# An expert stage that works through a list of 109 tiles formed on the chip, with weights loaded per tile and fp32 products on row and column halves

## The chip, the cores and the metric

The kernel runs on one core of a Trainium2 chip. The metric is the device time of one execution in microseconds; the median of three runs of the kernel before is 3006.93 us. Engines are named PE (TensorE, the matrix engine), DVE (VectorE), ACT (ScalarE), POOL (GpSimd) and SP (SyncE, which here only issues transfers).

## The reference, cut to what matters

The model embeds 16 images (a gated 3x3 convolution, 3136 tokens each) and 16 texts (77 tokens, a six-layer transformer), joins them to 16 x 3213 = 51408 tokens of 64 channels, runs linear attention over every sequence, and then a mixture of experts with one expert per token and a fixed capacity. Only this last part is touched by the change. In outline:

```python
B, L, D, F, E = ..., 64, 256, 8          # 51408 tokens, D = 64, F = 256, 8 experts
p = softmax(rmsnorm(h) @ gate_w + gate_b)  # one expert per token: the largest p
cap = ceil(1.25 * tokens / E)              # 8033; later tokens of an expert are dropped
y = relu(x @ w1[e] + b1[e]) @ w2[e] + b2[e]   # for the tokens kept
out = h + clip(y * p)                      # a dropped token keeps h
```

All products are of fp32 accuracy.

## The kernel before, in words

**Stages.** Stage 1 (to about 1200 us) runs the convolutions and, beside them, the text layers. Stage 2 (to 2280 us) runs attention over 16 batches in a software pipeline; DVE forms the gate, the expert and the place of each token in it, SP stores `h + attention` to `out`, and POOL scatters the rows (64 channels, a shift, a scale, the probability and the token's number: RW = 68 floats) into a DRAM buffer `slots_scratch`, 27 indirect DMAs per batch (L1222). The buffer has eight experts x 16 tiles x 504 places, cleared with zeros in stage 1 (L444).

**Stage 3, the expert stage** (from 2280 us), works through all 8 x 16 = 128 tiles of 504 places in order. A tile that no token fell into is worked like the others; its rows carry the number 0, which becomes an index beyond the end, so that the scatter drops it. Per tile t, with buffers q = t % 4:

- SP loads the tile into R[q] (`load_r`, L518) once `e_o` says that DVE is done with the tile four before (L535). Weights W1E, W2E, B1E and B2E are loaded once per expert, two sets (`load_w`, L512 to L515).
- ACT normalises in four operations, R to RX (`normalise`, L1154). DVE splits RX into an upper and a lower part, side by side in 128 columns (L1698, L1701), so that fp32r products give fp32 accuracy; it splits W1 per expert (L1689 to L1693).
- PE (`slot`, L929) turns RX in four transposes (L952); ACT copies to XE; PE multiplies with W1H and W1L, four products of 128x504 (L938); ACT adds the bias and takes ReLU into HE, twice 504 columns; PE multiplies with W2E, two fp32 products of 504 columns (L959); ACT adds the bias into YTS (64x504); PE turns it back in four transposes (L946).
- DVE (`slot`, L1706 to L1726) computes the indices IDX[q], scales, cleans and clips in seven operations of 126x256 and adds h into OE[q]. Before it writes IDX[q] it waits on `e_sc` until the scatter of the tile four before has landed (L1712).
- POOL waits for `e_o` and issues four indirect scatters, 126 rows each, from OE[q] to `out` (L1251).

Each engine runs its slots in program order: in slot t PE does the first product of tile t-1, the turn back of t-2, the turn of t and the second product of t-1. ACT does YTS of t-2, HE of t-1, XE of t and the normalisation of t+1; DVE does the split of t and the end of t-2. `all_tiles` (L392) unrolls the first four slots of each expert and loops over the rest. Almost all ACT operations carry line L969, and all products L561, since helpers record them.

## Time and profile before

| | |
|---|---|
| median of 3 runs | 3006.93 us (3003.34 to 3008.89) |
| the profiled execution | 2997.54 us, its span 2995.7 us |
| busy, share of the span | PE 82%, DVE 72%, ACT 58%, POOL 45% |
| instructions | 53662 |

The page gives busy time per engine and the chain of work that ended last. The trace behind it can be asked by stretch of time; "idle before, releaser" is the time in which an engine stood still just before a group and what ended it. "Issue" there means that the engine waited for nothing that the profile shows.

### The profile page before, as it was taken

The numbers are of one execution on the slowest core, as the hardware profiler recorded it, in microseconds if no ns is written. First come the engines' busy times: TensorE is split into PE (matmuls) and PEld (weight loads), VectorE is DVE, ScalarE is ACT, GpSimd is POOL, SyncE is SP. The second block draws the span as 40 slices with busy tenths as digits, with TensorE's granted clock in tenths as the row PEclk, the third lists the DMA queues.
The fourth block names the chain that finished last, engine by engine and source line by source line (L and its number), as shares of the span: only waits on it lengthen the run. The fifth ranks groups of instructions, "written<-read, shape, count | busy, mean of one in ns | idle before, by whom it ended". The sixth has DMA issues, their size and how long they took to land.

```text
span 2995.7 us, 53662 instructions
## 1 busy us (share of the span) xinstructions
PE 2451.0 (82%) x18343; PEld 1677.7 (56%) x18343; DVE 2151.7 (72%) x4971; ACT 1739.1 (58%) x4186; POOL 1340.1 (45%) x1203
## 2 busy tenths in 40 slices
PE   4999999999999998488888888888704877787784
PEld 3666666666666666366666666676602333333332
DVE  4666776667766666578888888888633877777775
ACT  2555555555555555266776676667614776676764
POOL 1000110001100010004777777777785777777777
PEclk9999999999999999687888888788757999899988
DMA  2322322223232232001112112111111111111110
GB/s 63 94 77 77 90 78 84 78 77 93 74 86 76 80 89 61 28 26 39 38 42 58 35 32 47 38 30 27 28 22 26 33 41 52 41 40 39 52 27 15
DMA packets 200477, 159.67 MB, mean 53 GB/s; under 512 B 104804, under 2 KB 178603, under 8 KB 200252
## 3 DMA queue, kind: packets, MB, share of 16 engines
q1 hardware_dynamic: 162939, 140.06, 17.0%
q0 software_dynamic: 37312, 16.67, 3.0%
q8 instruction: 135, 2.21, 0.3%
q14 instruction: 91, 0.74, 0.1%
HBM read 96.13 MB, written 74.37 MB: 57 GB/s over the span
## 4 chain that ended last, share of the span: by engine, by line
PE 24%; issue 23%; POOL 20%; DVE 20%; ACT 7%; DMA 4%; POOLq 1%; SPq 0%; DVEq 0%; ACTq 0%
PE PS L561 20%; POOL slots_scratch L1222 15%; DVE TS L1305 5%; POOL out L1251 4%; DMA out<-OE,IDX 4%; ACT S L969 3%; PE PS L629 2%; ACT PR L969 2%; DVE SB_ L1332 2%; DVE mx L1331 2%; DVE SB_ L1329 2%; PE PS L608 1%; ACT L969 1%; DVE QT L1725 1%; DVE QT L1722 1%
## 5 line engine op out<-in xcount | busy, mean ns | idle before, releaser
L1251 POOL DMA_INDIRECT out<-OE,IDX x512 | 536.7, 1048 | 175.1 <-issue 138.7
L1222 POOL DMA_INDIRECT slots_scratch<-ROW,SLOT x432 | 535.4, 1239 | 129.5 <-issue 129.5
L969 ACT ACTIVATE S<-PS,b2c 128x448 f32<-128x448 f32 (+1 forms) x560 | 316.9, 629 | 140.9 <-PE PS L561 140.9
L1305 DVE SCALAR_TENSOR_TENSOR TS<-S,PA 128x448 f32<-128x448 f32 x448 | 274.3, 633 | 105.8 <-ACT S L969 96.2
L561 PE MATMUL PS<-WQ,XNT 64*119 64x128 f32 x2592 | 297.8, 337 | 19.2
L1209 POOL COPY XB<-XNt 77x128 f32<-77x128 f32 x96 | 30.2, 314 | 599.4 <-PE PS L561 500.7
L561 PE MATMUL PS<-H,w2c 64*128 64x224 f32 x2240 | 287.3, 385 | 0.0
L561 PEld LDWEIGHTS PS<-WQ,XNT 64*119 64x119 f32 x2592 | 220.6, 214 | 106.3 <-PE PS L561 70.6
L561 PE MATMUL PS<-HE,W2E 128*64 128x504 f32 x512 | 275.9, 667 | 0.4 <-ACT HE L969 0.4
L1196 POOL TENSOR_TENSOR strs<-st,halfneg 77x8 f32<-77x8 f32 (+1 forms) x25 | 42.1, 1685 | 482.7 <-DVE st L1278 482.7
L561 PE MATMUL PS<-TS,w3c 128*64 128x224 f32 x2240 | 232.5, 354 | 0.0
L969 ACT ACTIVATE RX<-R 126x64 f32<-126x64 f32 x516 | 184.8, 431 | 75.1 <-DMA R<-slots_scratch 73.6
L952 PE MATMUL PS<-ident,RX 126*128 126x126 f32 x512 | 86.8, 296 | 172.3 <-DVE RX L1701 172.2
L561 PE MATMUL PS<-PA,w1c 128*64 128x224 f32 x1792 | 219.1, 366 | 2.5 <-DVE XS L1374 1.8
L561 PEld LDWEIGHTS PS<-H,w2c 64*128 64x128 f32 x2240 | 202.1, 194 | 30.0 <-ACT S L969 3.7
L1404 DVE TENSOR_TENSOR KX<-XT,hmask 128x308 f32<-128x308 f32 x96 | 46.6, 486 | 223.5 <-ACT XT L969 223.5
L561 PEld LDWEIGHTS PS<-TS,w3c 128*64 128x64 f32 x2240 | 160.1, 137 | 56.1 <-issue 5.4
L969 ACT ACTIVATE SQ<-ROW,ms 119x64 f32<-119x64 f32 x432 | 143.5, 335 | 71.0 <-DVE ms L1671 71.0
L969 ACT ACTIVATE HE<-PS,B1E 128x504 f32<-128x504 f32 x256 | 160.2, 677 | 34.3 <-PE PS L561 31.0
L561 PEld LDWEIGHTS PS<-PA,w1c 128*64 128x64 f32 x1792 | 120.7, 139 | 88.9 <-issue 50.1
L1230 POOL TENSOR_TENSOR rr<-vv,halfneg 119x27 f32<-119x27 f32 x16 | 74.7, 4672 | 195.6 <-DVE vv L1648 195.6
L952 PEld LDWEIGHTS PS<-ident,RX 126*128 126x128 f32 x512 | 57.4, 149 | 185.8 <-issue 127.0
(227 smaller groups left out, 5598.1 us busy)
## 6 DMA issues: line engine op xcount, KB each, us to landing
PA<-in_x_pad SPq DMA_DIRECT2D x224, 145.0 KB, 2.9
PB<-in_x_pad SPq DMA_DIRECT2D x224, 116.0 KB, 2.8
R<-slots_scratch SPq DMA_DIRECT2D x129, 133.9 KB
slots_scratch<-zeros SPq DMA_DIRECT2D x96, 178.5 KB, 2.7
X<-h_scratch SPq DMA_DIRECT2D x16, 803.2 KB
out<-ROW SPq DMA_DIRECT2D x16, 803.2 KB
h_scratch<-OT SPq DMA_DIRECT2D x112, 112.0 KB, 1.9
out<-OE,IDX POOLq DMA_INDIRECT x512
```

Of the source, the lines that this page charges most:

```text
L561: return nc.tensor.matmul(o, w, r, start=start, stop=stop)
L629: last = nc.tensor.transpose(PS[0:SEQ, 6 + s, o:o + SEQ], PR[:, s, o:o + SEQ], ident[0:SEQ, 0:SEQ])
L952: last = nc.tensor.transpose(PS[:, q % 2, SP_ * k4:SP_ * k4 + SP_], RX[q % 2][:, k4, :, :].rearrange("p a c -> p (a c)"), ident[0:SP_, 0:SP_])
L969: return nc.scalar.activation(o, i, f, **kw)
L1222: gp.indirect_dma_start(out=slots_d[:, :], out_offset=bass.IndirectOffsetOnAxis(ap=SLOT[par][:, j:j + 1], axis=0), in_=ROW[par][:, j, :], ...
L1230: gp.tensor_tensor(rr2[:, :], vv2[:, :], halfneg[0:CP, 0:CH], ALU.pow).then_inc(z["p_pow"], 1)
L1251: gp.indirect_dma_start(out=out_rows, out_offset=bass.IndirectOffsetOnAxis(ap=IDX[q][:, k4:k4 + 1], axis=0), in_=OE[q][:, k4, :], in_offse ...
L1305: ve.scalar_tensor_tensor(TS[0:m, c, :].rearrange("p (r w) -> p r w", w=HW), S[0:m, c, :].rearrange("p (r w) -> p r w", w=HW), 1.0, views( ...
L1329: ch.after(ve.tensor_tensor(SB_[:, :, :], PS[0:SEQ, 6:8, 0:HALFS], bias_t[:, :, :], ALU.add))
L1331: ch.after(ve.reduce_max(mx[:, :], s3, AX))
L1332: ve.tensor_tensor(s3, s3, bc(mx[:, :].unsqueeze(2), [SEQ, HEADS, SEQ]), ALU.subtract).then_inc(z["soft_sub"], 1)
L1404: ve.tensor_tensor(KX[:, :, :], bc(XT[:, :].unsqueeze(1), [P, HEADS // 2, SEQ]), bc(hmask[:, :].unsqueeze(2), [P, HEADS // 2, SEQ]), ALU.m ...
```

## The change

The expert stage works through a list of 109 tiles. No routing can fill more than LIVE = (51408 + 8 x 503) // 504 = 109 tiles of 504 places. After the last routing step, PE sums the experts' counts, DVE compares them with the first places of all 128 tiles, counts the used ones, appends the unused ones and picks for each place of the list its tile (17 small operations); SP stores the list to DRAM (`used_scratch`) and reads each entry into a register before it issues that tile's load. As the expert of a tile isn't known when the program is built, the weights of all experts are packed in DRAM at the start of the kernel (five copies issued by SP; 128 rows of 1548 bytes for each expert), and each tile loads its own into WE[q], beside R[q] and on the same semaphore. The split of x and W1 goes; instead a transpose turns two of a tile's four groups of 126 rows at once, with the channels of one on partitions 0 to 63 and of the other on 64 to 127, so that two transposes do for a tile, and both products are plain fp32: the first in pairs on row halves, the second in pairs on column halves, 252 columns each. HE keeps 2 x 504 columns per partition; XE and YTS become 128x252. PLACE, a list of partition numbers, is one more constant.

```diff
+PAIR = 2 * SP_
+LIVE = (TOK + E * (ST - 1)) // ST
+WHOLE = (LIVE - 1) // 4 * 4
+WPK = FF + 2 * C + 3
...
+    experts_d = nc.dram_tensor("experts_scratch", (E, P, WPK), F32, kind="Internal").ap()
+    used_d = nc.dram_tensor("used_scratch", (CP, 1), I32, kind="Internal").ap()
...
-        RX = [sb(f"RX{i}", [SP_, 4, 2, C]) for i in range(2)]
-        XE = [sb(f"XE{i}", [P, ST]) for i in range(2)]
-        HE = [sb(f"HE{i}", [P, 2, ST]) for i in range(2)]
+        RX = [sb(f"RX{i}", [SP_, 4, C]) for i in range(2)]
+        XE = [sb(f"XE{i}", [P, PAIR]) for i in range(2)]
+        HE = [sb(f"HE{i}", [P, 2, 2, PAIR]) for i in range(2)]
...
+        WE = [sb(f"WE{i}", [P, WPK]) for i in range(4)]
+        YTS = sb("YTS", [P, PAIR])
...
-            expert(0, 0, 0)
-            expert(1, 1, 0)
-            with eng.Fori(1, E // 2) as h:
-                for ep in range(2):
-                    expert(2 * h + ep, ep, h)
-            for q in range(2):
-                slot(E * TILES_E + q, q, 0, E // 2, new=True, live=False)
+            for q in range(4):
+                slot(q, q)
+            with eng.Fori(1, WHOLE // 4) as k:
                 for q in range(4):
+                    slot(k * 4 + q, q)
+            for t in range(WHOLE, LIVE + 2):
+                slot(t, t % 4, live=t < LIVE)
 
         def rounds_of(t, q):
-            return 4 * (t - q) + 16
+            return 8 * (t - q) + 32
...
             load_tile(0, 0, 0)
             load_tile(1, 1, 0)
+            W2_AT, B1_AT, B2_AT = FF, FF + 2 * C, FF + 2 * C + 2
+            sp.dma_start(experts_d[:, :, 0:FF], ew1).then_inc(z["wpk"], 16)
+            sp.dma_start(experts_d[:, :, W2_AT:B1_AT], ew2.rearrange("e p f c -> e p (f c)")).then_inc(z["wpk"], 16)
+            sp.dma_start(experts_d[:, :, B1_AT:B2_AT], eb1).then_inc(z["wpk"], 16)
+            for half in range(2):
+                sp.dma_start(experts_d[:, C * half:C * half + C, B2_AT:WPK], eb2, allow_slow_non_contiguous=True).then_inc(z["wpk"], 16)
...
+            def load_r(i, q):
+                tile = sp.value_load(used_d[bass.ds(i, 1), 0:1], min_val=0, max_val=E * TILES_E - 1)
+                e = tile // TILES_E
+                if not isinstance(i, int) or i >= 4:
+                    sp.wait_ge(z["e_o"], i - 3)
                 sp.dma_start(R[q][:, :, :].rearrange("p j c -> p (j c)"),
-                             slots_f[bass.ds(t * (ST * RW), ST * RW)].rearrange("(p f) -> p f", p=SP_)
+                             slots_f[bass.ds(tile * (ST * RW), ST * RW)].rearrange("(p f) -> p f", p=SP_)
                              ).then_inc(e_in[q], 16)
+                sp.dma_start(WE[q][:, :], experts_d[e]).then_inc(e_in[q], 16)
+
+            sp.wait_ge(z["wpk"], 80)
+            sp.wait_ge(z["u_out"], 1)
+            sp.dma_start(used_d[:, :], TILEI[:, :]).then_inc(z["u_st"], 16)
+            sp.wait_ge(z["u_st"], 16)
             for par in range(2):
                 sp.wait_ge(scat[par], 16 * CH * (NB // 2) + 16)
             for q in range(4):
                 load_r(q, q)
...
                     for f in range(2):
-                        for n, w1 in enumerate((W1H, W1L)):
-                            last = mm(PS[:, 2 + 2 * (1 - q % 2) + f, 0:ST], parts(w1[w][:, P * f:P * f + P]),
-                                      parts(XE[1 - q % 2][:, :]), start=(n == 0), stop=(n == 1))
+                        for a in range(2):
+                            rows = slice(C * a, C * a + C)
+                            last = mm(PS[:, 2 + 2 * (1 - q % 2) + a, 256 * f:256 * f + PAIR], w[rows, P * f:P * f + P],
+                                      XE[1 - q % 2][rows, :])
...
-                    for k4 in range(4):
-                        last = nc.tensor.transpose(PS[:, q % 2, SP_ * k4:SP_ * k4 + SP_],
-                                                   RX[q % 2][:, k4, :, :].rearrange("p a c -> p (a c)"),
+                    for p in range(2):
+                        last = nc.tensor.transpose(PS[:, q % 2, SP_ * p:SP_ * p + SP_],
+                                                   RX[q % 2][:, 2 * p:2 * p + 2, :].rearrange("p a c -> p (a c)"),
                                                    ident[0:SP_, 0:SP_])
...
                     for f in range(2):
-                        pe.wait_ge(z["e_h"], 2 * t - 1 + f)
-                        last = mm(PS[0:C, 6, 0:ST], W2E[w][:, f, :], HE[1 - q % 2][:, f, :], start=(f == 0),
-                                  stop=(f == 1))
+                        wait_first(z["e_h"], 2 * t - 1 + f)
+                        for a in range(2):
+                            last = mm(PS[C * a:C * a + C, 6, 0:PAIR], w[:, FF + C * f:FF + C * f + C],
+                                      HE[1 - q % 2][:, f, a, :], start=(f == 0), stop=(f == 1))
...
+            pe.wait_ge(z["u_count"], 1)
+            mm(PS[0:CP, T2, 0:E], ONES[0:CP, :], CR[:, :]).then_inc(z["u_mm"], 1)
             all_tiles(pe, slot)
...
+            for n in range(TILES_E):
+                gp.memset(STARTS[:, :, n:n + 1], float(ST * n))
...
-            with pool.Fori(0, E * TILES_E // 4) as k:
+            with pool.Fori(0, WHOLE // 4) as k:
                 for q in range(4):
+                    scatter_out(k * 4 + q, q)
+            for t in range(WHOLE, LIVE):
+                scatter_out(t, t % 4)
...
+            dve.wait_ge(z["u_mm"], 1)
+            ud.after(ve.tensor_tensor(USED[:, :].rearrange("p (e n) -> p e n", e=E),
+                                      bc(PS[0:CP, T2, 0:E].unsqueeze(2), [CP, E, TILES_E]), STARTS[:, :, :], ALU.is_gt))
+            ud.after(ve.tensor_tensor_scan(COUNT[:, :], PICK[:, :], USED[:, :], 0.0, ALU.mult, ALU.add))
...
+            ve.tensor_scalar(TILEI[:, :], TILE[:, :], -1.0, None, ALU.add).then_inc(z["u_out"], 1)
...
-                    ve.tensor_scalar(WU[:, 0:FF].bitcast(I32), W1E[ep][:, :].bitcast(I32), UPPER, None,
-                                     ALU.bitwise_and).then_inc(z["e_wu"], 1)
-                    dve.wait_ge(z["e_wu"], e + 1)
-                    ve.tensor_tensor(parts(W1L[ep][:, :]), W1E[ep][:, :], WU[:, 0:FF], ALU.subtract)
-                    ve.tensor_copy(parts(W1H[ep][:, :]), WU[:, 0:FF]).then_inc(z["e_wp"], 1)
-                if live:
-
-                    x = RX[q % 2]
-                    dve.wait_ge(z["e_x"], t + 1)
-                    ve.tensor_scalar(x[:, :, 0, :].bitcast(I32), x[:, :, 1, :].bitcast(I32), UPPER, None,
-                                     ALU.bitwise_and).then_inc(z["e_xu"], 1)
-                    dve.wait_ge(z["e_xu"], t + 1)
-                    ve.tensor_tensor(x[:, :, 1, :], x[:, :, 1, :], x[:, :, 0, :], ALU.subtract
-                                     ).then_inc(z["e_xp"], 1)
```

## Rows read from the trace of the kernel before

**Rows 1.** The page: busy time, share of the span, instructions.
```profile
PE 2451.0 (82%) x18343; PEld 1677.7 (56%) x18343; DVE 2151.7 (72%) x4971; ACT 1739.1 (58%) x4186; POOL 1340.1 (45%) x1203
```

**Rows 2.** Table by stretch: us, busy per engine, clock, DMA share, GB/s.
```profile
2298.68:2991.14 692.46, 539.43 (x2008) 247.50 (x2006) 522.80 (x1664) 476.44 (x1002) 536.69 (x512) 0.91 0.15 38
2280.75:2298.68 17.93, 12.43 (x42) 6.35 (x43) 6.44 (x23) 11.49 (x27) 0.00 (x0) 0.70 0.11 32
```

**Rows 3.** Groups of POOL, 2298 us on: busy, mean ns, idle before.
```profile
L1251 POOL DMA_INDIRECT out<-OE,IDX x512 | 536.7, 1048 | 175.1 <-issue 138.7 <-DVE OE L1726 36.4
```

**Rows 4.** Timeline, start of the expert stage: start us, duration us.
```profile
2280.75 26.27 SPq L518 DMA_DIRECT2D R<-slots_scratch  x7
2282.97 1.43 ACT L969 ACTIVATE RX<-R 126x64 f32<-126x64 f32 x4 [52.69 <-DMA R<-slots_scratch]
...
2297.30 0.43 DVE L1726 TENSOR_TENSOR OE<-QT,R 126x256 f32<-126x256 f32 x1
2298.68 0.98 POOL L1251 DMA_INDIRECT out<-OE,IDX  x1 [19.29 <-DVE OE L1726]
...
2301.62 0.42 DVE L1726 TENSOR_TENSOR OE<-QT,R 126x256 f32<-126x256 f32 x1
```

**Rows 5.** The waits, 2300 to 2980 us: us in total, times, longest.
```profile
DVE IDX L1713 <- DMA out<-OE,IDX: 87.9, 89, 1.9
...
SPq L518 <- DVE OE L1726: 564.8, 124, 8.0
```

**Rows 6.** The timeline at the end of the expert stage, POOL and DVE.
```profile
2971.70 0.98 POOL L1251 DMA_INDIRECT out<-OE,IDX  x1 [0.31 <-issue]
...
2972.51 0.30 DVE L1721 TENSOR_SCALAR QT<-QT 126x256 f32<-126x256 f32 x1
...
2972.99 1.13 POOL L1251 DMA_INDIRECT out<-OE,IDX  x1 [0.30 <-issue]
2973.30 0.42 DVE L1724 TENSOR_TENSOR QT<-QT 126x256 f32<-126x256 f32 x1
2973.88 0.45 DVE L1725 COPY_PREDICATED QT<-QT 126x256 f32<-126x256 int32 x1 [0.15 <-DVE QT L1724]
2974.36 0.43 DVE L1726 TENSOR_TENSOR OE<-QT,R 126x256 f32<-126x256 f32 x1
...
2990.16 0.98 POOL L1251 DMA_INDIRECT out<-OE,IDX  x1 [0.30 <-issue]
```

**Rows 7.** The groups of DVE, and one of ACT, in the expert stage.
```profile
L1701 DVE TENSOR_TENSOR RX<-RX 126x256 f32<-126x256 f32 x124 | 54.7, 441 | 4.3
...
L1698 DVE TENSOR_SCALAR RX<-RX 126x256 int32<-126x256 int32 x124 | 36.9, 298 | 2.8 <-issue 1.5 <-ACT RX L969 0.7
...
L969 ACT ACTIVATE HE<-PS,B1E 128x504 f32<-128x504 f32 x251 | 157.2, 677 | 32.6 <-PE PS L561 29.3
```

**Rows 8.** Timeline of PE: stage 1's pairs, early and later; the second product.
```profile
49.83 4.24 PE L561 MATMUL PS<-H,w2c 64*128 64x224 f32 x20
...
60.15 1.03 PE L561 MATMUL PS<-H,w2c 64*128 64x224 f32 x8
...
2628.88 1.91 PE L561 MATMUL PS<-HE,W2E 128*64 128x504 f32 x4
```

**Rows 9.** The page: DMA issues, KB each, median us to landing.
```profile
PA<-in_x_pad SPq DMA_DIRECT2D x224, 145.0 KB, 2.9
```

**Rows 10.** Timeline after the last routing: DVE's last step, POOL's last scatter.
```profile
2235.31 0.22 DVE L1642 TENSOR_TENSOR SLOT<-gs 119x27 int32<-119x27 f32 x1
...
2278.32 1.08 POOL L1222 DMA_INDIRECT slots_scratch<-ROW,SLOT  x1 [0.30 <-issue]
```

**Rows 11.** Timeline at the kernel's start: next image loads, PE's product.
```profile
55.75 0.47 SPq L429 DMA_DIRECT2D PA<-in_x_pad  x1
...
64.67 1.36 PE L561 MATMUL PS<-PA,w1c 128*64 128x224 f32 x12
```

**Rows 12.** DMA queues, first 25 us: packets, MB, share of 16 engines.
```profile
q1 hardware_dynamic: 4771, 3.13, 47.9%
```

More of the change, by code:

```diff
@@ L74 @@
 assert CLEARS * P * 357 == SLOTS * RW
+assert LIVE <= CP
 def early_fusion(nc, x_pad, x_txt, pos_ids, tw1, tb1, tw2, tb2, tw3, tb3, emb, iw, pw, ln1w, ln1b, ln2w, ln2b,
@@ L105, in early_fusion @@
         WQ = sb("WQ", [P, QW + 2 * HID])
-        WU = sb("WU", [P, FF])
         G2 = sb("G2", [P, 2, E])
@@ L1157, in normalise, with slot @@
                 for k4 in range(4):
-                    last = fn(RX[q % 2][:, k4, 1, :], R[q][:, k4, 0:C], ACT.Identity, bias=R[q][:, k4, C:C + 1],
+                    last = fn(RX[q % 2][:, k4, :], R[q][:, k4, 0:C], ACT.Identity, bias=R[q][:, k4, C:C + 1],
                               scale=R[q][:, k4, C + 1:C + 2])
                 last.then_inc(z["e_x"], 1)
-            def slot(t, q, ep, h, new=False, live=True):
+            def slot(t, q, live=True):
                 if exists(t, 2):
@@ L1245, in _, with scatter_out @@
             pool.wait_ge(z["o_st"], 16 * NB + 16)
[L1246 to L1254 removed]
+            def scatter_out(t, q):
+                pool.wait_ge(z["e_o"], t + 1)
+                if not isinstance(t, int):
+                    pool.sem_inc(z["passed_pool"], 1)
+                for k4 in range(4):
+                    gp.indirect_dma_start(out=out_rows,
+                                          out_offset=bass.IndirectOffsetOnAxis(ap=IDX[q][:, k4:k4 + 1], axis=0),
+                                          in_=OE[q][:, k4, :], in_offset=None, bounds_check=TOK - 1,
+                                          oob_is_err=False).then_inc(e_sc[q], 16)
+            with pool.Fori(0, WHOLE // 4) as k:
+                for q in range(4):
+                    scatter_out(k * 4 + q, q)
+            for t in range(WHOLE, LIVE):
+                scatter_out(t, t % 4)
         @block.vector
@@ L1678, in _ @@
             all_batches(dve, batch, halves=True)
+            ud = Chain(dve, z["ud"], 0)
+            tiles = E * TILES_E
+            ud.after(ve.tensor_scalar(NUMBER[:, :], STARTS[:, :, :].rearrange("p e n -> p (e n)"), 0.0, 1.0, ALU.mult, ALU.add))
+            ve.tensor_copy(PICK[:, :], NUMBER[:, :])
+            ud.after(ve.memset(FREE_[:, :], 0.0))
+            ud.after(ve.tensor_tensor_scan(NUMBER[:, :], PICK[:, :], PICK[:, :], 0.0, ALU.mult, ALU.add))
+            dve.wait_ge(z["u_mm"], 1)
@@ new lines, in _ @@
+            ud.after(ve.tensor_tensor(USED[:, :].rearrange("p (e n) -> p e n", e=E),
+                                      bc(PS[0:CP, T2, 0:E].unsqueeze(2), [CP, E, TILES_E]), STARTS[:, :, :], ALU.is_gt))
+            ud.after(ve.tensor_tensor_scan(COUNT[:, :], PICK[:, :], USED[:, :], 0.0, ALU.mult, ALU.add))
+            ud.after(ve.tensor_scalar(FREE_[:, :], COUNT[:, :], -1.0, COUNT[:, tiles - 1:tiles], ALU.mult, ALU.add))
+            ud.after(ve.tensor_tensor(FREE_[:, :], FREE_[:, :], NUMBER[:, :], ALU.add))
@@ new lines, in _ @@
+            ud.after(ve.tensor_tensor(COUNT[:, :], COUNT[:, :], FREE_[:, :], ALU.subtract))
+            ud.after(ve.tensor_tensor(COUNT[:, :], COUNT[:, :], USED[:, :], ALU.mult))
+            ud.after(ve.tensor_tensor(COUNT[:, :], COUNT[:, :], FREE_[:, :], ALU.add))
+            ud.after(ve.tensor_scalar(COUNT[:, :], COUNT[:, :], -1.0, PLACE[:, 0:1], ALU.add, ALU.is_equal))
+            ud.after(ve.tensor_tensor(PICK[:, :], COUNT[:, :], NUMBER[:, :], ALU.mult))
+            ud.after(ve.reduce_sum(TILE[:, :], PICK[:, :], AX))
@@ L1703, in slot @@
+            def slot(t, q, live=True):
                 if not exists(t, 2):
```

109 lines of the change are left out of this document (36 added, 73 removed).

## Prediction

> **What bounds the kernel now.** The kernel has three stages, and the change lies in the last, so I read the profile from the end. The page's busy shares [rows 1] point the wrong way: POOL, with 45%, has the lowest share. The table by stage, from the first scatter of an expert tile to the end of the last (692.46 us), has all four engines busy for 69 to 78% of it [rows 2]: no engine looks full. The groups of that stretch decide it [rows 3]: POOL runs 512 indirect scatters of 1.048 us, and of its 175.1 us idle, 138.7 are "issue" (it waits for nothing) and 36.4 stand against DVE's OE. Of these, 19.3 are the one wait for the first tile [rows 4]. The other 155.8 us over 511 gaps are 0.305 us each, which is the gap seen between any two scatters, whoever is named. So POOL is never short of work: 4 x (1.048 + 0.305) = 5.41 us per tile, and 128 tiles x 5.41 = 692.5 us, the whole stretch. The waits agree: DVE stands 87.9 us before writing IDX, because the scatter that last read this buffer hasn't landed [rows 5]. DVE is ahead by the ring of four buffers and is held by POOL. At the end DVE writes its last OE at 2974.79 and POOL still drains its queue until 2991.14 [rows 6]. Hence the stage costs one thing: tiles x POOL time per tile. What is won on PE, ACT or DVE is worth nothing by itself.
>
> **Fewer tiles.** POOL issues four scatters for every tile, used or empty, and the number of tiles falls from 128 to 109 (LIVE = (51408 + 8 x 503) // 504). 19 x 5.41 = 102.8 us go. This is the main term. The four scatters of a tile are unchanged.
>
> **POOL time per scatter.** Alone, with DVE idle, a scatter takes 0.98 us (the last row of [rows 6]); the mean of 1.048 has 0.063 us more, 0.25 us per tile, and the long ones stand beside a dense run of DVE work. The change takes L1698 and L1701 from DVE: 0.298 + 0.441 = 0.74 us [rows 7] of the 522.80 / 128 = 4.08 us that DVE is busy per tile [rows 2], 18%. If the excess falls with DVE's busy time, 0.045 us per tile go, 109 x 0.045 = 4.9 us. The bounds: no excess left, 109 x 0.25 = 27 us gained; the excess doubled, because the remaining operations sit closer together or because the weight loads disturb POOL, 27 us lost. I take the 5 us gain, since the rows tie the excess to DVE.
>
> The scatters that grew show which operations matter [rows 6]: the one at 2971.70 kept its 0.98 us beside a TENSOR_SCALAR (L1721), and that at 2972.99 grew to 1.13 us beside a TENSOR_TENSOR and a COPY_PREDICATED. The Trainium skill, "SBUF — State Buffer", Who interferes with whom, says that tensor_scalar and copies in their two-port modes lock GpSimd out for the whole operation, and that an operation with two SBUF inputs holds up only a GpSimd instruction that reads SBUF. By the first half, one of three wide tensor_scalars (L1698) goes and a third of the excess with it, 9 us instead of 5; the two scatters above speak against that half and fit the second, by which L1701, one of six such operations, takes 4.5 us along.
>
> **TensorE, not on the path.** Per tile, four fp32r products of 504 columns become four fp32 products of 64 rows x 252 columns, in pairs on row halves; two fp32 products of 504 columns become four of 252, in pairs on column halves. Pairs of this shape run in stage 1: eight records (four products) of 64x224 take 1.03 us [rows 8], so x 252/224 = 1.16 us for either product. The second takes 1.91 us now. If pairs didn't overlap, it would be twice this. At the lower clock, 20 records take 4.24 us [rows 8], so eight of 252 columns 1.91 us. Transposes go from eight to four. PE's chain in a slot is then at most 1.91 (up) + 0.68 (the first ReLU; HE stays at 2 x 504 elements) + 1.91 (down) = 4.5 us even at the lower clock, under 5.4. Cost nothing; its cover is POOL.
>
> **ScalarE and VectorE, not on the path.** XE and YTS are halved in length, HE and the four normalisations stay; ACT has 476.44 / 128 = 3.7 us of work per tile now [rows 2], less after. DVE goes from 4.08 to 3.3 us. While POOL's queue is still empty, one OE follows the other in 4.32 us (2297.30 to 2301.62 [rows 4]), so even today the other engines can run at 4.3 us per tile; they only get faster, and POOL can't be starved by them.
>
> **Weights with every tile.** SP now issues two loads for each tile: R and 387 x 4 x 128 bytes = 198 KB of weights, and ACT and PE wait for both. Of what bounds this from above there is no row with two such loads; the nearest are R itself, 2.2 us from issue to the first normalisation [rows 4], and loads of 145 KB with 2.9 us [rows 9]. I take 3 to 3.5 us for both. Does it matter? A buffer must be back within four tile times, 4 x 5.37 = 21.5 us. The very first tile, on cold engines, took from its load (2280.75) to its OE (2297.73) 17.0 us [rows 4]. Adding 1.3 us of landing gives 18.3, before the gains above (0.74 on DVE, some 0.2 on XE, about 0.8 in the second product) are taken off. It stays under 21.5. Cost nothing while POOL paces; the slack is 3 us or more.
>
> **The register read.** SP reads the tile's number from DRAM, ahead of the wait for e_o, so this runs while SP would wait anyway (SP waits 564.8 us in 124 waits for DVE's OE [rows 5]). Queued behind it is only the next pair of loads. No row has a read of DRAM into a register. From below it is 0.05 us, as register operations; from above I take a whole load's 2.2 us [rows 4]. With two issues of some 0.35 us SP needs at most 3 us of 5.4. So it costs nothing per tile, and up to 2.2 us once, before the first load. The Trainium skill, "DMA: Bandwidth & Descriptors", Latency and other measured facts, gives about 0.6 us as the floor of a tensor_load; by it the one exposed read would cost 0.6 us, and no run here shows it yet.
>
> **The list.** One product, seventeen small DVE operations of at most 0.44 us (they have 128 elements; 256-wide ones take that [rows 7]), and a store: some 7.5 + 3 us after DVE's last routing step at 2235.31. POOL issues the last slot scatters until 2279.40 [rows 10], so 44 us cover 10.5. Cost nothing; if that cover were gone, 10 us.
>
> **Fill.** First load to first scatter is 17.93 us [rows 2]. Register read + up to 2.2, weight landing + 1.3, DVE, XE, YTS and product gains about -2. I take + 1, with bounds -2 and + 4.
>
> **Start.** SP issues five packing copies behind the first x loads, within some 30 us of the start; POOL issues sixteen small memsets while it waits for the first layer norm. The next x loads are issued from 55.75 on and the product that reads them starts at 64.67 [rows 11]. The copies are some 5100 short packets; 4771 packets of the constants and first images took 47.9% of 16 engines x 25 us [rows 12], 40 ns each. 5100 x 40 ns over 16 engines are 13 us, over 8 (the outer dimension is 8) 26 us: done by 56, before anything else wants the queue. At twice that price they end near 82 and hold the third image tile for up to 20 us, which TensorE doesn't make up. I take 1.
>
> **Sum** on the profiled execution of 2997.5 us (span 2995.7): - 102.8 - 4.9 + 1 + 1 = - 105.7, giving 2891.8. The median of the runs is 3006.9, 9.4 above; by it the forecast is 3006.9 - 105.7 = 2901.
>
> **Rivals.** (A) *SP becomes the bound.* Register read, address arithmetic and two issues stand in series on one queue. It decides only from 5.4 us per tile, and makes the kernel slower from 692.5 / 109 = 6.35 us on, that is from a read of 5.6 us. At 7 us per tile: 109 x 7 = 763, + 70, so 3077. For it: nothing in the trace bounds such a read. Against: a whole load of 134 KB takes 2.2. Chance 0.06. (B) *TensorE becomes the bound at the lower clock.* Its busy share falls, and the granted clock, 0.91 here [rows 2], with it; if in addition the halves run one after the other, the slot's chain is 3.8 + 0.68 + 3.8 = 8.3 us, 905 us, time 3220. It needs both; stage 1 shows the pairs overlap. Chance 0.02. (C) *POOL's scatters get dearer* beside loads that more than double the bytes: 0.15 us each more, 0.6 per tile, + 65 us, so 2966. Against: nothing ties the long scatters to loads. Chance 0.07; beyond 0.24 us each, nothing is won (0.02). (D) *The start costs 10 to 20 us more*: 2911 to 2921; 0.08. (E) *The change doesn't drop tiles*: LIVE is fixed at build time for loops of all engines, and can't fail. 0. (F) *POOL's excess goes away*: 2901 - 22 = 2879. Chance 0.05. Forecast: 0.70.
>
> **Range and chances.** 2878 (F) to 2932 (excess doubled, or D): it leaves out most of C, A and B. A measurement of this kernel can tell about 0.2% (6 us) from no change. Faster by more: forecast, F, D, and C: 0.90. Within 0.2%: 0.02. Slower: A and B, 0.08.
>
> **What would show it.** Right: 436 scatters at 1.03 to 1.05 us with gaps of 0.305; an expert stretch of some 585 us; DVE still waiting for scatters before IDX; PE pairs with eight records in about 1.2 us. Stages 1 and 2 unchanged, and the first slot scatters where they were. Wrong: POOL waiting for DVE's OE in every tile, ACT waiting for R or WE for over 0.5 us per tile (A), PE at 1.2 GHz with ACT's HE waiting (B), scatters above 1.1 us (C), the first tiles of stage 1 later than 65 us (D).

## The result, and the profile after

| | before | after |
|---|---|---|
| median of the runs | 3006.6 us (3003.3 to 3008.9, 4 runs) | 2904.9 us (2898.8 to 2906.8, 4 runs) |
| profiled execution, time | 2997.5 us | 2898.8 us |
| its span | 2995.7 us | 2896.7 us |
| expert stage, first scatter to end of the last | 692.5 us | 591.2 us |

The ratio of after to before is 0.965, 95% interval 0.963 to 0.967: 102 us faster. The forecast was 2901 us.

The busy times of the profile's page, beside [rows 1]: every engine works less, and POOL has the lowest share still.

```profile
PE 2292.6 (79%) x18477; PEld 1637.2 (57%) x18477; DVE 1997.6 (69%) x4497; ACT 1602.2 (55%) x4030; POOL 1266.0 (44%) x1143
```

The table by stretch for the stage and for its fill, with the columns of [rows 2]:

```profile
2299.64:2892.00 592.36, 378.07 (x2124) 204.19 (x2120) 367.20 (x1184) 340.67 (x844) 458.63 (x436) 0.82 0.28 73
2283.43:2299.64 16.21, 10.20 (x60) 5.49 (x60) 4.36 (x16) 10.92 (x28) 0.00 (x1) 0.70 0.31 84
```

POOL was busy for 77.5% of the stage and still is. DVE fell from 75 to 62%, ACT from 69 to 58%, PE from 78 to 64%: all three now have visibly more room than POOL. Bytes per us have nearly doubled (38 to 73 GB/s), and POOL's gaps are as they were. PE's granted clock fell with its work, from 0.91 to 0.82.

The groups of instructions in the stage, one per engine that matters (columns as in [rows 3] and [rows 7]):

```profile
L1252 POOL DMA_INDIRECT out<-OE,IDX x436 | 458.6, 1052 | 151.4 <-issue 117.0 <-DVE OE L1739 34.3
L558 PE MATMUL PS<-HE,WE 128*64 128x252 f32 x872 | 162.5, 491 | 1.4 <-ACT HE L968 1.1
L968 ACT ACTIVATE RX<-R 126x64 f32<-126x64 f32 x431 | 154.6, 429 | 212.5 <-DMA WE<-experts_scratch 212.5
```

The first row answers [rows 3]. There are 436 scatters = 4 x 109. Of the 151.4 us idle before them, 18.8 is the wait for the first tile; the other 132.6 over 435 gaps are 0.305 us each, as before. So POOL still is never short of work, and a tile costs it 4 x (1.052 + 0.305) = 5.43 us. The name DVE beside 34.3 us is, but for those 18.8 us, not a wait for DVE: the other 51 gaps are as long as the ones called issue.

The waits from 2300 to 2860 us, and then SP's own over the whole span (us in total, times, longest), beside [rows 5]:

```profile
ACT RX L968 <- DMA WE<-experts_scratch: 212.5, 104, 3.3
DVE IDX L1726 <- DMA out<-OE,IDX: 154.7, 91, 2.7
...
PE PS L943 <- ACT YTS L968: 100.0, 48, 3.7
```

```profile
SPq L525 <- DVE OE L1739: 180.9, 104, 4.9
```

DVE's wait for a landed scatter has grown from 87.9 to 154.7 us: DVE is further ahead of POOL. But there is a second large wait that was not there, ACT for the weights, 212.5 us or 2.0 per tile. Before, ACT's wait for R was 20.9 us in all from 2300 to 2980 us. On its own it looks like the new bound. It isn't (POOL's row), but the experiments ask how far off it is.

### The profile page after: what moved, and what is told of

Its sections match the earlier page's. It is cut to its first block, busy times and chain, and to the rows that moved or that the text cites. A ratio compares the mean times of both kernels' runs of the same rounds, so it can differ in the third digit from the quotient of the medians.

```text
span 2896.7 us, 53875 instructions
## 1 busy us (share of the span) xinstructions
PE 2292.6 (79%) x18477; PEld 1637.2 (57%) x18477; DVE 1997.6 (69%) x4497; ACT 1602.2 (55%) x4030; POOL 1266.0 (44%) x1143
## 4 chain that ended last, share of the span: by engine, by line
PE 25%; issue 23%; POOL 21%; DVE 19%; ACT 7%; DMA 4%; POOLq 1%; DVEq 0%; SPq 0%; ACTq 0%
PE PS L558 20%; POOL slots_scratch L1222 16%; DVE TS L1312 5%; POOL out L1252 4%; DMA out<-OE,IDX 3%; ACT S L968 3%; PE PS L626 3%; ACT PR L968 2%; DVE SB_ L1339 2%; DVE mx L1338 2%; DVE SB_ L1336 2%; PE PS L605 1%; ACT L968 1%; DVE QT L1738 1%; POOL rr L1236 1%
## 5 line engine op out<-in xcount | busy, mean ns | idle before, releaser
L1252 POOL DMA_INDIRECT out<-OE,IDX x436 | 458.6, 1052 | 151.4 <-issue 117.0
L968 ACT ACTIVATE RX<-R 126x64 f32<-126x64 f32 x436 | 156.3, 429 | 267.5 <-DMA WE<-experts_scratch 267.5
L943 PE MATMUL PS<-ident,YTS 128*126 128x128 f32 x218 | 51.9, 325 | 187.8 <-ACT YTS L968 100.3
L558 PEld LDWEIGHTS PS<-PA,w1c 128*64 128x64 f32 x1792 | 120.5, 139 | 87.9 <-issue 49.7
L558 PE MATMUL PS<-HE,WE 128*64 128x252 f32 x872 | 162.5, 491 | 1.4 <-ACT HE L968 1.1
L943 PEld LDWEIGHTS PS<-ident,YTS 128*126 128x126 f32 x218 | 24.1, 156 | 234.5 <-issue 229.6
L558 PE MATMUL PS<-XE,WE 64*128 64x252 f32 x872 | 153.6, 480 | 0.7 <-ACT XE L968 0.6
```

Source lines behind the costliest of these rows:

```text
L558: return nc.tensor.matmul(o, w, r, start=start, stop=stop)
L943: last = nc.tensor.transpose(PS[0:SP_, 7, P * p:P * p + P], YTS[:, SP_ * p:SP_ * p + SP_], ident[:, :])
L968: return nc.scalar.activation(o, i, f, **kw)
L1252: gp.indirect_dma_start(out=out_rows, out_offset=bass.IndirectOffsetOnAxis(ap=IDX[q][:, k4:k4 + 1], axis=0), in_=OE[q][:, k4, :], in_offse ...
```

## The experiments

Times are medians, of four runs where nothing else is said; ratios are to the kernel before on the same chip. The kernel before gave medians of 3006.8 to 3012.8 us on the chips of these runs.

### Is it only the number of tiles?

**The list at 119 and at 96 tiles.** The changed kernel with one constant set by hand.

```diff
-LIVE = (TOK + E * (ST - 1)) // ST
+LIVE = 119          # and 96
```

> The changed kernel with a list of 119 tiles instead of 109; ten more unused tiles are worked through, nothing else differs. Theory (POOL's four scatters set the time of every tile, used or not): + 10 x 5.43 = + 54 us to 2959 us, POOL's scatters and gaps per piece unchanged at 1.05 and 0.305 us. Rival (an unused tile is cheaper than a used one, so that the gain of the change came from elsewhere): clearly under + 54 us.

> The changed kernel with a list of 96 tiles; the last 13 entries of the list are left out. Theory: - 13 x 5.43 = - 70.5 us to 2834 us. To be held against the old machinery with the same 96 tiles: if what is gained lies in the number of tiles alone, the two are within 6 us of each other; if the list, the weight loads and the fp32 halves have a price or a gain of their own, the difference is that price.

**The old machinery with 12 tiles for each expert instead of 16.** The kernel before: weights kept per expert, fp32r products split in two, no list. It runs 96 tiles; tokens that lie in an expert's last four tiles get no result.

```diff
+WT = 12
-                with eng.Fori(1, TILES_E // 4) as k:
+                with eng.Fori(1, WT // 4) as k:
...
+                t = t + (TILES_E - WT) * (t // WT)
```

> The kernel before, with its own weight loads per expert, split and fp32r products, but with only the first 12 of the 16 tiles of each expert; what tokens lie in the other four tiles of an expert isn't computed. Theory: 3006.6 - 32 x 5.41 = 2833.5 us, the same as the changed kernel with 96 tiles within 6 us (-0.25 us per tile x 96 = 24 us either way would show a price of the new machinery). Rival (the new machinery costs or gains per tile): over 10 us apart.

**The list at 80 tiles.**

> The changed kernel with a list of 80 tiles in place of 109. The last 29 entries of the list are left out: with this routing they hold no rows, so nothing of the output is missing here, but another routing could need them. If each tile costs 4 x (1.052 + 0.305) = 5.43 us whatever it holds, 2904.9 - 29 x 5.43 = 2747 us. If tiles with no rows were cheaper on the chip (all their rows are dropped by the bounds check) the step from 96 to 80 is smaller than 16 x 5.43 = 87 us from the 2837 measured at 96.

| kernel | tiles | median us | ratio, interval |
|---|---|---|---|
| before | 128 | 3006.6 | 1 |
| list119 | 119 | 2954.3 | 0.9805 (0.9785 to 0.9824) |
| after | 109 | 2904.9 | 0.965 (0.963 to 0.967) |
| list96 | 96 | 2837.1 | 0.9416 (0.9387 to 0.9444) |
| before96 | 96 | 2836.7 | 0.9431 (0.9405 to 0.9457) |
| list80 | 80 | 2746.4 | 0.9129 (0.9100 to 0.9158) |

From 119 to 80 tiles the ratio falls by 0.0676, or 203 us: 5.2 us per tile, with the intervals some 0.3 either way; from 109 to 80 by medians it is 158.5 us, 5.47 per tile. The tiles in these steps of the list hold no rows; the step from 96 to 80 is 91 us against 87 for full price: a tile with no rows costs what a full one costs. The trace after shows it too: its first 272 scatters (the 68 tiles that the last experiment below keeps) take 1.053 us on average, the 164 behind them 1.049, and the gaps are 0.305 us in both parts. The scatter rows of the old machinery and of the list, both at 96 tiles:

```profile
L1253 POOL DMA_INDIRECT out<-OE,IDX x384 | 403.5, 1051 | 136.3 <-issue 104.6
```

```profile
L1252 POOL DMA_INDIRECT out<-OE,IDX x384 | 405.3, 1056 | 135.5 <-issue 103.0
```

They are nearly the same row (0.005 us in the mean), and the medians differ by 0.4 us, where either ratio's interval is some 8 us each way. So weights per tile, fp32 products and halves, which are most of the diff, are together worth nothing that these runs can tell at this pace. They allow the list, and the list pays.

### Do the weight loads cost anything?

**Small weight loads.** All loads stay, but after the first four tiles each brings 32 bytes of a row's 1548 into the buffer. The products then use what is left in it, which is wrong for most tiles.

```diff
-                sp.dma_start(WE[q][:, :], experts_d[e]).then_inc(e_in[q], 16)
+                n = WPK if isinstance(i, int) and i < 4 else 8
+                sp.dma_start(WE[q][:, 0:n], experts_d[e][:, 0:n]).then_inc(e_in[q], 16)
```

> The changed kernel with the 193 KB of weights loaded only for the first four tiles; later tiles load 32 bytes per partition in their place (as many descriptors, a hundredth of the bytes), so tiles of later experts use wrong weights. Rival C of the prediction (loads make the scatters dearer) has the scatter mean fall from 1.05 towards 1.0, 10 to 20 us faster. Theory (POOL paces, bytes don't matter): scatter mean 1.05, time within 3 us of the changed kernel; ScalarE's waits for WE shrink and nothing follows from it.

2906.5 us, ratio 0.9657 (0.9634 to 0.968): no change. The scatter row of its page:

```profile
L1253 POOL DMA_INDIRECT out<-OE,IDX x436 | 459.6, 1054 | 151.6 <-issue 116.4
```

The bytes neither lengthen the scatters (rival C) nor set ACT's wait: ACT still stands 2.07 us per wait (142.6 us in 69 waits from 2330 to 2700 us; 141.6 us in 69 in the changed kernel) for a load with a 48th of the bytes. The number of packets in that stretch hardly changed (28272 for 28336), so this run doesn't tell a fixed time per load from a price per packet; nor does it take the packets' share out of rival C.

### How far off is the next bound?

**Two scatters of four**, in the kernel before and in the changed one. Half of the rows are not written. Two runs of each, and of the next kernel.

```diff
-                for k4 in range(4):
+                for k4 in range(2):
```

> The kernel before with two of the four scatters of every tile left out (half of the rows aren't written), so that POOL needs 2.7 us per tile and no longer sets the pace. What is left is the next bound of the old machinery. Theory, from the 4.32 us between two OEs while POOL's queue was empty: VectorE at about 4.3 us per tile, stage 128 x 4.3 = 553 us, 692.5 - 553 = 139 us less, 2868 us. Rival: if another engine had been as near as POOL, the gain would be small.

> The changed kernel with the same two scatters left out. Four candidates for its next bound: VectorE (3.63 us between the first two OEs), the ring of four buffers (15.25 us from first load to first OE, 3.8 us per tile), ScalarE (3.1 us), and SP, which in the trace after waits 1.74 us per tile and so is taken 3.7 to 4.2 us by a register read, address arithmetic and two issues. Theory: SP or the ring, 3.8 to 4.2 us per tile, stage 109 x 4 = 436 us, about 2750 us. If the pace stays at 5.4 us, loads and not POOL set it, and the explanation of the change falls.

**The same, with the tile's number from the loop counter instead of the list.** Some tiles are then the wrong ones.

```diff
-                tile = sp.value_load(used_d[bass.ds(i, 1), 0:1], ...)
+                tile = i
```

> As half_after, and SP takes the tile's number from its loop counter instead of reading it from DRAM (tiles 0 to 108 in order, so the rest of the tiles isn't computed). If SP's register read sets the pace of half_after, this one goes to VectorE's 3.6 to 3.7 us per tile, some 30 to 50 us faster; if the landing of the weights or the ring sets it, no difference.

Measured: 2907.4, 2810.6 and 2802.3 us; ratios 0.9667 (0.9647 to 0.9686), 0.9345 (0.9326 to 0.9364) and 0.9317 (0.9299 to 0.9336). The pages' scatter rows, first of the kernel before with two scatters, then of the changed one with two, then without the read:

```profile
L1251 POOL DMA_INDIRECT out<-OE,IDX x256 | 261.5, 1022 | 346.9 <-DVE OE L1726 299.1
```

```profile
L1252 POOL DMA_INDIRECT out<-OE,IDX x218 | 221.9, 1018 | 297.3 <-DVE OE L1739 254.8
```

```profile
L1252 POOL DMA_INDIRECT out<-OE,IDX x218 | 223.5, 1025 | 284.8 <-DVE OE L1739 242.6
```

This is what a starved POOL looks like: most of its idle time stands against DVE. Busy plus idle, less some 19 us for the first tile, over the tiles is the pace of the other engines: (261.5 + 346.9 - 19) / 128 = 4.60 us before, (221.9 + 297.3 - 19) / 109 = 4.59 after, 4.49 without the read. So the others were **not** at 4.32 us per tile as the prediction had it (by which the first of these runs should have won 139 us, and it won 99), and the change did not make them faster, though it took 0.74 us from DVE and shortened PE's and ACT's work. The two paces are alike, but they have different causes.

**In the kernel before it is DVE itself.** The row by stretch for DVE alone (us, busy, clock, DMA share, GB/s), and three OEs in the timeline with two scatters:

```profile
2312.00:2898.00 586.00, 518.06 (x1668) 0.99 0.15 38
```

```profile
2502.64 0.43 DVE L1726 TENSOR_TENSOR OE<-QT,R 126x256 f32<-126x256 f32 x1
...
2506.96 0.43 DVE L1726 TENSOR_TENSOR OE<-QT,R 126x256 f32<-126x256 f32 x1
...
2511.64 0.42 DVE L1726 TENSOR_TENSOR OE<-QT,R 126x256 f32<-126x256 f32 x1
```

DVE is busy for 518 of 586 us. Of the 68 us left, it stands 3.7 for PE; most of the rest are gaps of 0.03 to 0.15 us between its own operations. Its steps from OE to OE alternate, 4.32 and 4.68 us (108 of the 127 are one or the other), and are longer where a new expert's W1 is split: 4.6 on average. The 4.32 us of [rows 4] is the shorter of the two.

**In the changed kernel it is another thing.** DVE there is busy for 342 of the 460 us from 2320 to 2780. The register read costs 0.1 us of the pace at most; SP is not what sets it. What does stands in the timeline of the changed kernel with two scatters (start us, duration us, then engine, line and names):

```profile
2501.11 0.43 DVE L1739 TENSOR_TENSOR OE<-QT,R 126x256 f32<-126x256 f32 x1
...
2501.70 0.36 SPq L525 DMA_DIRECT2D R<-slots_scratch  x1
...
2502.30 0.35 SPq L528 DMA_DIRECT2D WE<-experts_scratch  x1
...
2504.91 1.44 ACT L968 ACTIVATE RX<-R 126x64 f32<-126x64 f32 x4 [1.56 <-DMA WE<-experts_scratch]
...
2506.25 0.45 ACT L968 ACTIVATE YTS<-PS,WE 128x252 f32<-128x252 f32 x1
...
2506.80 0.41 PE L943 MATMUL PS<-ident,YTS 128*126 128x128 f32 x2 [1.88 <-issue]
...
2507.25 0.43 DVE L1728 TENSOR_TENSOR QT<-PS,R 126x256 f32<-126x256 f32 x1 [1.08 <-PE PS L943]
...
2510.22 0.43 DVE L1739 TENSOR_TENSOR OE<-QT,R 126x256 f32<-126x256 f32 x1
...
2510.84 0.36 SPq L525 DMA_DIRECT2D R<-slots_scratch  x1
```

Read it as a ring. An OE at 2501.11 frees a buffer; SP issues R and WE; they have landed 3.2 us after R's issue; ACT normalises that tile (1.4). Only then, because ACT works in order, comes the YTS of the tile two places ahead of it; PE turns it back, DVE clips and adds it (3.4 us from L1728 to the end of L1739), and its OE frees the buffer for the load at 2510.84. From load to load that is 9.14 us, and one other load (2505.90) lies between: two tiles for 9.14 us, 4.57 per tile. The ring of four buffers is in effect two deep, since ACT's wait for a new tile stands ahead of the finishing of an older one. It is a chain of single steps (landing, ACT, PE, DVE one after the other), so a shorter operation helps only where it lies on that chain. DVE's split, which the change took out, had been the bound; the ring that came in its place, with weights to land, is as slow. One ring is shown here; the mean pace, 4.59, agrees with it.

With four scatters per tile POOL takes 2 x 5.43 = 10.9 us for two tiles. By these numbers the real slack is 1.7 us in two tiles, 0.9 per tile. It is an estimate: PE's granted clock was 0.90 from 2320 to 2780 us of this run, and is 0.82 with four scatters.

### Why did the scatters not get shorter?

**VectorE's two operations put back**, with the same shapes but on scratch buffers, at the head of every slot that has a tile.

```diff
+                    ve.tensor_scalar(PADA[:, :].bitcast(I32), zeros[0:SP_, 0:4 * C].bitcast(I32), -4096, None,
+                                     ALU.bitwise_and).then_inc(z["e_pa"], 1)
+                    dve.wait_ge(z["e_pa"], t + 1)
+                    ve.tensor_tensor(PADB[:, :], zeros[0:SP_, 0:4 * C], PADA[:, :], ALU.subtract
+                                     ).then_inc(z["e_pb"], 1)
```

> The changed kernel with the two removed VectorE operations put back as work of the same kinds and sizes (126x256, one with one input, one with two) on scratch tiles at the head of every slot; their results aren't used. The prediction's step (the excess of a scatter over 0.985 us falls with VectorE's busy time) has it that scatters get longer by 0.01 us each, + 5 us. The trace after shows 1.052 instead of 1.048 with 18% less VectorE work, so the rival is that these two operations never mattered: scatter mean 1.05, time within 3 us of 2905.

**The opposite, in the kernel before**: its lines 1698 and 1701 cut to one column of 64.

```diff
-                    ve.tensor_scalar(x[:, :, 0, :].bitcast(I32), x[:, :, 1, :].bitcast(I32), UPPER, None,
+                    ve.tensor_scalar(x[:, :, 0, 0:1].bitcast(I32), x[:, :, 1, 0:1].bitcast(I32), UPPER, None,
...
-                    ve.tensor_tensor(x[:, :, 1, :], x[:, :, 1, :], x[:, :, 0, :], ALU.subtract
+                    ve.tensor_tensor(x[:, :, 1, 0:1], x[:, :, 1, 0:1], x[:, :, 0, 0:1], ALU.subtract
```

> The kernel before with its two operations per tile on VectorE that split the weights' operand in two (lines 1698 and 1701) cut to one column of 64; the low halves of the products are wrong then, and are zeroed once at the start. If each pass on VectorE adds to the scatter in proportion to its time, as my prediction had it, the scatter's mean falls from 1.048 to about 1.037 and the time by some 5 us. If what kept the changed kernel's mean at 1.052 is that those two operations fell beside no scatter or cost them nothing, mean and time stay within 0.003 us and 2 us.

**The clip chain left out** of the changed kernel: six operations between L1728 and the last addition go.

```diff
-                ch.after(ve.tensor_scalar(GE_[:, :, :], YE[:, :, :], -FMAX, None, ALU.is_ge))
-                ve.tensor_tensor(EQ[:, :, :], YE[:, :, :], YE[:, :, :], ALU.is_equal)
...
-                ve.tensor_tensor(OE[r][:, :, :], CE[:, :, :], R[r][:, :, 0:C], ALU.add).then_inc(z["e_o"], 1)
+                ve.tensor_tensor(OE[r][:, :, :], YE[:, :, :], R[r][:, :, 0:C], ALU.add).then_inc(z["e_o"], 1)
```

> The changed kernel with the clip chain of the expert stage left out (six of VectorE's operations per tile; the output is the FFN's value plus the residual, unclipped). Theory that the scatter's excess over 0.985 us comes from VectorE's passes on SBUF beside it: the 436 scatters fall from 1.052 to about 1.00 us, with gaps of 0.305 still, so about 5.2 us per tile and some 20 to 25 us less than the changed kernel, about 2882 us. Rival, that the excess is the stage's own (the engine's descriptors, the outer loop): the mean stays at 1.05 and the time at 2905 within 4 us. Either way the chain of a tile is shorter by about 2 us, which is worth nothing as long as GpSimd's scatters are the bound.

Measured: 2911.6 us (0.9675, 0.9653 to 0.9696), 3009.0 us (0.9994, 0.998 to 1.0007, ten runs) and 2872.6 us (0.9548, 0.9517 to 0.958). The pages' scatter rows in the same order:

```profile
L1254 POOL DMA_INDIRECT out<-OE,IDX x436 | 463.2, 1062 | 152.6 <-issue 116.4
```

```profile
L1252 POOL DMA_INDIRECT out<-OE,IDX x512 | 539.4, 1053 | 174.9 <-issue 138.4
```

```profile
L1252 POOL DMA_INDIRECT out<-OE,IDX x436 | 430.6, 988 | 148.9 <-issue 131.4
```

Without the clip chain every scatter takes 0.98 to 0.99 us and 32 us go: 436 x 0.064 = 28 us of scatters, and 2.5 us of chain before the first one. So the excess comes from VectorE, as predicted, but all of it from the clip chain. Cutting the two operations that the change removes did nothing to the kernel before: 1.053 beside 1.048, where the proportion asks for 1.037. Putting two like them into the changed kernel gave a mean of 1.062, 0.010 more, and 6.7 us in the medians. That proves no price: the means of list119 and counted, which have no such operations, are 1.058 and 1.061, and the intervals of the two ratios overlap. (In these three traces even a scatter that starts beside nothing takes 0.993 us instead of 0.988, half of the 0.010; no run here says why.) By "in proportion to DVE's busy time" the clip chain could have carried only its share of the excess, and it carried all: the proportion was wrong.

The timeline of the changed kernel shows what decides, POOL and DVE together:

```profile
2500.66 0.42 DVE L1728 TENSOR_TENSOR QT<-PS,R 126x256 f32<-126x256 f32 x1
2500.89 0.99 POOL L1252 DMA_INDIRECT out<-OE,IDX  x1 [0.31 <-issue]
...
2502.11 0.42 DVE L1735 SCALAR_TENSOR_TENSOR QT<-QT 126x256 f32<-126x256 f32 x1
2502.18 1.21 POOL L1252 DMA_INDIRECT out<-OE,IDX  x1 [0.30 <-issue]
...
2503.63 0.42 DVE L1739 TENSOR_TENSOR OE<-QT,R 126x256 f32<-126x256 f32 x1
2503.70 1.22 POOL L1252 DMA_INDIRECT out<-OE,IDX  x1 [0.31 <-issue]
2505.22 0.98 POOL L1252 DMA_INDIRECT out<-OE,IDX  x1 [0.30 <-issue]
```

The scatters at 2502.18 and 2503.70 start while an operation with both inputs in SBUF runs, and take 1.2 us. That at 2500.89 starts under L1728, which has one input in PSUM, and that at 2505.22 under nothing: 0.99 and 0.98. Counted over the 355 scatters from 2340 to 2820 us of this trace, by the DVE operation (of 0.25 us or more) that runs at the scatter's start:

| running at the start | scatters | mean us |
|---|---|---|
| nothing wide | 176 | 0.987 |
| L1728, one input in PSUM | 43 | 0.987 |
| L1732, L1734, tensor_scalar | 8 | 0.99 |
| L1733, is_equal | 42 | 1.138 |
| L1735, scalar_tensor_tensor | 38 | 1.160 |
| L1739, final addition | 37 | 1.212 |
| L1738, copy_predicated | 10 | 1.122 |

(One more stands under L1737.) The start is what counts: without the clip chain, 92 scatters have the final addition running 0.5 us after their start and still take 0.986. The same count in the trace of the kernel before gives 35 scatters under L1701 with 1.040 us, 0.053 over those beside nothing: 35 of 354, or 0.005 us on the mean. So 0.005 us is about what the removal could bring. The changed kernel didn't get even that; that the phase between POOL and DVE moved meanwhile, so that other operations were hit more often, fits the counts but was not tested alone. The Trainium skill, "SBUF — State Buffer", Who interferes with whom, has the rule that fits: an operation with two SBUF inputs holds up a GpSimd instruction that reads SBUF. Its other half, that tensor_scalar in a two-port mode locks GpSimd out, hardly shows here, on few cases: the 8 scatters that began under L1732 and L1734 took 0.98 to 1.01 us; in the changed kernel with two scatters, 23 that began under L1732 took 1.02 us on average and 1.11 at most. That it is the port and not something else about these operations was not shown; the runs show that the chain is the cause, and the count at which moment.

### A version that beats both

**The number of used tiles counted on the chip.** The list is sized for the worst routing (109). Here the number of tiles that hold rows is stored beside the list, each engine reads it into a register, and all loops run to it, rounded up to a group of four. Nothing is left out, and by its bounds it holds for any routing; it was run with this one.

```diff
+            used = eng.value_load(many_d[0:1, 0:1], min_val=FEWEST, max_val=LIVE)
+            groups[id(eng)] = nc.snap((used + 3) // 4, ...)
...
-            with eng.Fori(1, WHOLE // 4) as k:
+            with eng.Fori(1, groups[id(eng)] + 1) as k:
```

> The changed kernel with the number of used tiles itself computed on the chip, written to DRAM and read into a register by every engine: the loops then run over the used tiles rounded up to a group of four, whatever the routing, and nothing is left out. Of the 436 scatters some 272 to 288 should be left (68 to 72 tiles). Pace as before 5.43 us per tile, so 37 to 41 tiles fewer are 201 to 223 us; against that the reading of the number by the engines before the stage (a store, its landing and a register read, 3 to 8 us, partly under the 19 us in which GpSimd waits for its first tile) and a group of four tiles at the end that runs without scatters on the other engines, up to 20 us if the kernel waits for it. Forecast 2695 us, 2680 to 2725. Rival: the loop of computed length costs each engine more per pass, which would show as gaps over 0.305 us between scatters.

2687.7 us, ratio 0.893 (0.8904 to 0.8956): 217 us less than the changed kernel. The scatter row of its page:

```profile
L1262 POOL DMA_INDIRECT out<-OE,IDX x272 | 288.7, 1061 | 101.3 <-issue 72.5
```

272 scatters are 68 tiles, after the rounding (65 to 68 hold rows), 41 fewer, which at 5.43 us are 223. The gaps stay at (101.3 - 18.7) / 271 = 0.305 us, so a loop of computed length costs POOL nothing per tile. The first scatter starts 2.8 us later than in the changed kernel (2302.4 for 2299.64), the tail after the last is 7.5 us for 5.9, and a scatter is 0.009 us dearer (2.4 us in all): 6.8 us together, which is what lies between the 223 us and the 215.6 by which the span is shorter (2681.1 for 2896.7). The group that the other engines run at the end without scatters lies beside POOL's last ones.

## Why the prediction was right

**Right: the main term.** POOL sets the stage at tiles x 5.41 us. 19 x 5.41 = 102.8 us was the term; the stage lost 692.46 - 591.2 = 101.3, and the 1.5 us between are about the scatters' own growth, 109 x 4 x 0.004 us = 1.7. Numbers of tiles from 128 to 68 fit one price.

**Wrong, by 6.6 us: the term for the scatters.** It said that the excess falls with DVE's busy time, 4.9 us gained, 0.011 us for each scatter; it rose by 1.7 us, 0.004 each. The 1.7 alone is no finding (list80 and counted, with the same VectorE work per tile, have means of 1.049 and 1.061), but in none of these kernels did the mean fall. The premise that failed is the proportion: the excess hangs on which operation runs when a scatter starts. The same rows were at hand: of [rows 6] the prediction noted that a tensor_scalar left a scatter alone, and still spread the excess over all of DVE's work. Of the two readings of the Trainium skill that the prediction worked out, the 9 us by the first was further off; the 4.5 us by the second took L1701 for one of six equal ones, and the count shows it to be the weakest (1.040 beside 1.08 to 1.21 in the trace of before).

**Right by size, for the wrong reason: the cover of the other engines.** It put the others at 4.32 us per tile, from two OEs while the queues were empty [rows 4], and the buffer ring at 17 + 1.3 us of 21.5, slack of 3 or more. Two tiles after a fill are no steady state: 4.32 us is the shorter of two alternating steps of a VectorE that needs 4.6 on average. "They only get faster" failed too: with the split gone, the others run at 4.59 us, by the ring, which closes over two tiles, not four, with a slack of 1.7 us in 10.9. The conclusion, cost nothing, held. By these numbers it would have failed with 1.7 us more of landing, or with a POOL faster by over 0.85 us per tile.

**Right: PE.** Pairs on halves overlap. The timeline of the fill has the same product at the lower and at the higher clock, where 1.91 and 1.16 us were expected; the two rows by stretch (columns as in [rows 2]) give the granted clock, 0.50 and 0.96:

```profile
2289.00:2292.00 3.00, 2.51 (x10) 1.56 (x10) 0.00 (x0) 2.09 (x6) 0.00 (x0) 0.50 0.62 166
2293.00:2295.00 2.00, 2.00 (x16) 1.08 (x15) 0.00 (x0) 1.89 (x7) 0.00 (x0) 0.96 0.03 8
```

```profile
2289.49 2.05 PE L558 MATMUL PS<-XE,WE 64*128 64x252 f32 x8 [0.56 <-ACT XE L968]
...
2293.72 1.12 PE L558 MATMUL PS<-XE,WE 64*128 64x252 f32 x8
...
2295.62 1.22 PE L558 MATMUL PS<-HE,WE 128*64 128x252 f32 x8
```

The 1.91 us came from the row at 49.83 us in [rows 8], read as one at the lower clock. The trace of the kernel before has no record of the clock ahead of 55.9 us; that of the changed kernel has the same row (49.56 us, also 4.24) and 0.50 from 41 to 53 us, so the reading holds. The clock fell as rival B had it (0.82), without effect.

**Landing: 3.3 us where 3 to 3.5 was taken**, and it does stand on ACT, 2.0 us per tile, which the prediction's list of signs would have read as rival A ("ACT waiting for R or WE for over 0.5 us per tile"). That sign was badly chosen: a wait of an engine with room says nothing. The sign that holds is POOL's gap.

**SP: underrated.** SP waits 180.9 us in 104 waits, 1.7 us per tile of 5.4, so it is busy for 3.7 us, over the 3 us given as the most. Still under POOL's, and the run without the read shows it is not next either. The read itself, of which the prediction had no row (instructions of L521: count, shortest, median and longest in ns):

```profile
L521 SPq TENSOR_LOAD <-used_scratch x109: 621/628/1084, 2282.2 to 2849.1; - x109
L521 SPq TENSOR_LOAD <-used_scratch_ptr x104: 1022/1163/1453, 2291.3 to 2842.8; - x104
```

From the fifth tile on an entry costs two loads into registers, of a pointer and of the entry, 1.8 us of SP's 3.7 per tile, within the 2.2 that the prediction took; what its "at most 3 us" left out are the register arithmetic, branches and gaps, 1.2 us.

**Fill.** From the last slot scatter's end (2280.85) to the first load 2.6 us pass, 1.35 before: the exposed read cost 1.2 us, between the 0.05 and 2.2 given. The load itself was 0.66 us of them, and register arithmetic the rest. The Trainium skill's 0.6 us for a tensor_load ("DMA: Bandwidth & Descriptors", Latency and other measured facts) agrees with the load, here 0.63 us in the median. The load to the first scatter takes 16.2 us for 17.9. Together - 0.5 us, where + 1 (- 2 to + 4) was taken.

**List and start.** The list's last operation ends at 2241.74 and its store is issued at 2241.82, under POOL's slot scatters until 2280.85: hidden, as said. The start's packing copies are issued from 23.88 to 32.91 us; the next image loads go out at 55.48 (55.75 before) and the product follows at 63.84 (64.67 before): 0 where 1 was taken.

**Sum.** Stage - 101.3, first scatter + 1.0 (stages 1 and 2 + 1.5, fill - 0.5), tail after the last scatter + 1.3 (5.9 for 4.6): - 99.0 in the span, and that is the measured difference. The forecast had - 105.7. Between the medians it is - 101.7.

## What to carry to other kernels

Where the queue of one engine sets a stage, look for its price per unit of work, busy plus gap, and then for how many of those units are real: a worst-case count held 109 units where at most 68 had work, and counting at run time was worth twice the change itself. An edit that touches every engine can be weighed in one question: does it change the number or the price of the pacer's units? Two equal paces need not have one cause: look at what the slowest engine waits for in each. And a ring of buffers is only as deep as the in-order queues let it be: follow one load to the next load of the same buffer before giving it all its depth.

## What the runs showed of the hardware

- An indirect scatter of 126 rows costs POOL 0.98 us and a gap of 0.305 us, whether its rows are written or dropped; nothing changed the gap in any kernel here, a loop of computed length included. In the changed kernel the scatter grew to between 1.12 and 1.21 us on average where it began under a VectorE operation with two SBUF inputs; in the kernel before it was 1.04 under L1701; it did not grow under one that reads PSUM (0.987).
- The pair of loads (WE is issued 0.6 us behind R) had landed 3.2 us after R's issue, and cutting WE from 1548 bytes a row to 32 didn't shorten ACT's wait for it: 2.05 us on average from 2330 to 2700 us, and 2.07. The number of packets stayed.
- A load of one list entry from DRAM into a register took 0.63 us in the median (109 of them, 0.62 to 1.08), and that of the pointer ahead of it in the loop 1.16 us.
- TensorE's granted clock in this stage went from 0.91 to 0.82 as its busy share went from 78 to 64%, and was 0.70 in the fill of both. The scatters and their gaps were the same at 0.91 and at 0.82. The first product of a tile, eight records, took 2.05 us at a granted clock of 0.50 and 1.12 at 0.96.
